# Expert weights addressed through registers by TensorE and ScalarE in a mixture-of-experts stage, in place of VectorE's copy

**Profiler page.** The page is one execution under the profiler, slowest core; times in us unless marked ns, Lnnn a source line. Parts: engine busy times, 40 slices in busy tenths (PEclk is TensorE's granted clock), DMA queues, the critical chain, the costliest instruction groups (busy, mean ns, idle before and its releaser), DMA issues.

```text
span 295.3 us, 7649 instructions
## 1 busy us (share of the span) xinstructions
PE 203.9 (69%) x2718; PEld 181.9 (62%) x2718; DVE 201.9 (68%) x468; ACT 170.7 (58%) x398; POOL 158.7 (54%) x179
## 2 busy tenths in 40 slices
PE   0072677988999996400049999999999999993000
PEld 0062544867888885200039999999999999993000
DVE  3999989685666658400028888888888888881594
ACT  1244616343545444000029999999999999992462
POOL 4273602777777777774005687665555575664000
PEclk9995559997999999555559999999999999999555
DMA  7999970111111111111992111111111111111998
GB/s 201 349 383 261 235 160 2 57 49 55 46 52 49 46 46 48 55 55 54 294 299 79 47 36 44 36 44 44 36 46 36 44 44 36 44 44 42 286 298 265
DMA packets 42017, 32.09 MB, mean 109 GB/s; under 512 B 3730, under 2 KB 39570, under 8 KB 41748
## 3 DMA queue, kind: packets, MB, share of 16 engines
q1 hardware_dynamic: 36500, 22.47, 29.2%
q0 software_dynamic: 4352, 9.05, 9.1%
q10 hardware_dynamic: 1152, 0.40, 0.6%
HBM read 15.91 MB, written 16.01 MB: 108 GB/s over the span
## 4 chain that ended last, share of the span: by engine, by line
POOL 45%; issue 22%; DVE 14%; SPq 8%; DMA 5%; ACT 2%; PE 2%; POOLq 0%; DVEq 0%
POOL y_dram L298 22%; POOL slot_dram L289 22%; DVE xn L516 5%; SPq L324 4%; SPq L337 3%; DMA wraw<-y_dram 2%; DMA xin<-in_x 2%; DVE st L498 1%; PE bank L726 1%; DMA slot_dram<-xs,slot_i 1%; DMA y_dram<-xT,xg 1%; DVE mv L501 1%; DVE took L560 0%; DVE xin L719 0%; ACT wraw L474 0%
## 5 line engine op out<-in xcount | busy, mean ns | idle before, releaser
L298 POOL DMA_INDIRECT y_dram<-xT,xg x72 | 72.8, 1011 | 60.4 <-ACT xT L443 56.2
L289 POOL DMA_INDIRECT slot_dram<-xs,slot_i x64 | 67.1, 1049 | 32.4 <-issue 17.7
L682 DVE COPY xs<-wsets 128x2184 int16 x54 | 39.8, 739 | 33.5 <-SPq L328 27.2
L686 DVE SCALAR_TENSOR_TENSOR xT<-bank,xT 128x512 f16<-128x512 f32 x72 | 49.5, 688 | 13.9 <-ACT xT L437 13.7
L726 PE MATMUL bank<-xT,xs 128*128 128x128 f16 x648 | 45.6, 221 | 0.0
L726 PE MATMUL bank<-xs,xT 128*128 128x128 f16 x648 | 45.1, 219 | 0.1
L437 ACT ACTIVATE xT<-bank 128x512 f16<-128x512 f32 x72 | 43.0, 597 | 1.3 <-PE bank L726 1.2
L423 ACT ACTIVATE xT<-bank 128x256 f16<-128x256 f16 x72 | 26.8, 373 | 27.0 <-PE bank L896 27.0
L896 PE MATMUL bank<-id,xg 128*128 128x128 f16 x144 | 21.1, 224 | 30.6 <-SPq L328 29.7
L726 PEld LDWEIGHTS bank<-xT,xs 128*128 128x128 f16 x648 | 38.6, 99 | 0.2
L726 PEld LDWEIGHTS bank<-xs,xT 128*128 128x128 f16 x648 | 38.4, 98 | 0.4 <-DVE xT L686 0.3
(11 more groups left out here) (151 smaller groups left out, 389.4 us busy)
## 6 DMA issues: line engine op xcount, KB each, us to landing
slot_dram<-xg SPq DMA_DIRECT2D x4, 1188.0 KB, 17.8
xg<-slot_dram SPq DMA_DIRECT2D x8, 528.0 KB, 7.3
wraw<-y_dram SPq DMA_DIRECT2D x16, 256.0 KB, 5.2
xin<-in_x SPq DMA_DIRECT2D x4, 512.0 KB, 6.5
wraw<-in_w1T SPq DMA_DIRECT2D x1, 2048.0 KB, 8.7
wraw<-in_w2T SPq DMA_DIRECT2D x1, 2048.0 KB, 14.1
out<-xin SPq DMA_DIRECT2D x8, 256.0 KB, 3.9
y_dram<-xT,xg POOLq DMA_INDIRECT x72, 2.2
```

Source lines behind the costliest of these rows:

```text
L289: po.indirect_dma_start(out=slot_dram, out_offset=bass.IndirectOffsetOnAxis(ap=slot_i[:, i:i + 1], axis=0), in_=xs[:, j, :], in_offset=Non ...
L298: po.indirect_dma_start(out=y_dram, out_offset=bass.IndirectOffsetOnAxis(ap=xg[:, t, 2 * C:2 * C + 2].bitcast(I32), axis=0), in_=yb[:, t % ...
L682: ve.tensor_copy(wset[u].bitcast(I16), wset_ints[:, ds(e, WSET)]).then_inc(S["set_ready"], 1)
L686: ve.scalar_tensor_tensor(hl[:, u % 2, :], hidden_bank[u][:, :], 0.0, hh[:, u % 2, :], ALU.max, ALU.subtract).then_inc(S["hl_ready"], 1)
```

**Timings so far.**

| | before |
|---|---|
| time, median of 3 runs | 298.15 us (296.86 to 298.33) |
| span of the profiled execution | 295.3 us |
| PE busy | 203.9 us, 69% |
| PEld busy | 181.9 us, 62% |
| DVE busy | 201.9 us, 68% |
| ACT busy | 170.7 us, 58% |
| POOL busy | 158.7 us, 54% |

**Reference program.**

```python
# x is [16, 256, 128]; E = 8 experts, F = 512, K = 2
xn = _layernorm(x, axis=-1)
# attention: q', k' = exp(proj - 0.5*|.|^2), kv = k'^T v, out = q' kv / sum(q')
x_flat = xn.reshape(-1, Cc)
logits = jnp.einsum('tc,ec->te', x_flat, router_w)
probs = jax.nn.softmax(logits, axis=-1)
top_w, top_idx = jax.lax.top_k(probs, K)
top_w = top_w / (jnp.sum(top_w, axis=-1, keepdims=True) + 1e-09)
h = jax.nn.relu(jnp.einsum('tc,efc->tef', x_flat, w1) + b1[None])
y = jnp.einsum('tef,ecf->tec', h, w2) + b2[None]
sel = jnp.take_along_axis(y, top_idx[:, :, None], axis=1)
ffn = jnp.einsum('tkc,tk->tc', sel, top_w)
return x + attention(xn) + ffn
```

**Patch.** VectorE's copy of each tile's weight set and the four buffers go. TensorE and ScalarE load the experts' offsets of four tiles (TensorE five) into registers once in each turn of the loop and address `wsets` through them: TensorE all weight operands of both layers and the bias row of the second, ScalarE the seeding bias, for which a second table of offsets, `eb_i`, is computed. Seeding waits on `hl_ready` of the tile that last used the bank. The eviction of the transposed rows goes from ScalarE to VectorE, ahead of the low part of the tile before.

```diff
--- before.py
+++ after.py
@@ -164,6 +164,7 @@
         cmp_t = sb("cmp_t", [P, NT + 4, E])
         et_f = sb("et_f", [P, NT + 4])
         et_i = sb("et_i", [P, NT + 4], I32)
+        eb_i = sb("eb_i", [P, NT + 4], I32)
 
         q2, k2, qf, kf2 = (xn[:, i, :, :].rearrange("p j c -> p (j c)") for i in range(4))
         vv2, oo2, oT = (sb(f"att{i}", [P, GN]) for i in range(3))
@@ -181,9 +182,6 @@
         hh = free2[:, 1024:1024 + 2 * F].rearrange("p (b f) -> p b f", b=2)
         hl = free2[:, 2048:2048 + 2 * F].rearrange("p (b f) -> p b f", b=2)
         yb = free2[:, 3072:3072 + 8 * C].bitcast(F32).rearrange("p (b c) -> p b c", b=4)
-
-        xs_free = xs[:, :, :].rearrange("p j c -> p (j c)")
-        wset = [free2[:, 4096:4096 + WSET]] + [xs_free[:, i * WSET:(i + 1) * WSET] for i in range(3)]
 
 
         names = """consts rw_in wsmall_in biases_in w1_in w2_in filled
@@ -192,7 +190,7 @@
             logits counts took_ready exp_in exp_out slots_known experts_known dve
             q_proj k_proj q_expo k_expo v_proj kv_sum nums o_trans wo_out
             q_sq k_sq q_feat k_feat v_ready kv_ready o_ready oT_ready acc_ready
-            rows_landed slots_tr slots_ready set_ready banks_set seeded h_ready hh_ready hl_ready y_ready y_out y_free y2_gated
+            rows_landed slots_tr slots_ready banks_set seeded h_ready hh_ready hl_ready y_ready y_out y_free y2_gated
             gates summed stored""".split()
         S = {n: sem(n) for n in names}
         x_in = [sem(f"x_in{i}") for i in range(4)]
@@ -418,18 +416,22 @@
             ac.activation(ex2[:, :], d2[:, :], ACT.Exp, scale=1.0 / RS).then_inc(S["exp_out"], 1)
 
 
-            def rows(t, b):
-                ac.wait_ge(S["slots_tr"], t + 1)
-                ac.activation(xgT[:, b, :, :].rearrange("p s c -> p (s c)"), bank[b][:, 0:P].bitcast(F16),
-                              ACT.Copy).then_inc(S["slots_ready"], 1)
-
-            def seed(t, u, first=False):
-
-                ac.wait_ge(S["set_ready"], t + 1)
+            seed_regs = [ctx.enter_context(ac.register(f"seed_set{i}")) for i in range(4)]
+            b1_flat = wsets[:, :].bitcast(F32)
+
+            def seed_experts(t):
+
+                ac.reg_load(seed_regs, eb_i[0:1, ds(t + 1, 4)])
+                return [ac.snap(x, min_val=0, max_val=(E - 1) * WSET // 2) for x in seed_regs]
+
+            def seed(t, u, e, first=False):
+
                 if first:
                     ac.wait_ge(S["banks_set"], 1 if u < 2 else 2)
+                else:
+                    ac.wait_ge(S["hl_ready"], t - 3)
                 ac.activation(hidden_bank[u][:, :].rearrange("p (f n) -> p f n", f=FC),
-                              wset[u][:, WSET - 2 * FC:].bitcast(F32).unsqueeze(2).to_broadcast([P, FC, P]),
+                              b1_flat[:, ds(e + (WSET // 2 - FC), FC)].unsqueeze(2).to_broadcast([P, FC, P]),
                               ACT.Copy).then_inc(S["seeded"], 1)
 
             def hidden(t, u):
@@ -443,26 +445,33 @@
                 ac.activation(yb[:, u, :], bank[4 + u % 2][:, 0:C], ACT.Copy, scale=1.0 / (WS * WS)).then_inc(S["y_out"], 1)
 
             attended(NG - 1)
-            seed(0, 0, first=True)
-            rows(0, 0)
-            rows(1, 1)
-            seed(1, 1, first=True)
+            ac.wait_ge(S["experts_known"], 2)
+            ac.wait_ge(S["biases_split"], 1)
+            e = seed_experts(0)
+            seed(0, 0, e[0], first=True)
+            seed(1, 1, e[1], first=True)
             hidden(0, 0)
-            for t in range(4):
-                seed(t + 2, (t + 2) % 4, first=(t < 2))
-                rows(t + 2, t % 2)
+            seed(2, 2, e[2], first=True)
+            hidden(1, 1)
+            output(0, 0, wait_free=False)
+            seed(3, 3, e[3], first=True)
+            hidden(2, 2)
+            output(1, 1, wait_free=False)
+            e = seed_experts(4)
+            for t in (2, 3):
+                seed(t + 2, t - 2, e[t - 2])
                 hidden(t + 1, (t + 1) % 4)
                 output(t, t, wait_free=False)
             with ac.Fori(1, NT // 4 - 1) as r:
+                e = seed_experts(r * 4 + 2)
                 for u in range(4):
-                    seed(r * 4 + u + 2, (u + 2) % 4)
-                    rows(r * 4 + u + 2, u % 2)
+                    seed(r * 4 + u + 2, (u + 2) % 4, e[u])
                     hidden(r * 4 + u + 1, (u + 1) % 4)
                     output(r * 4 + u, u)
+            e = seed_experts(NT - 2)
             for t in range(NT - 4, NT):
                 if t + 2 < NT:
-                    seed(t + 2, (t + 2) % 4)
-                    rows(t + 2, t % 2)
+                    seed(t + 2, (t + 2) % 4, e[t + 4 - NT])
                 if t + 1 < NT:
                     hidden(t + 1, (t + 1) % 4)
                 output(t, t % 4)
@@ -649,6 +658,7 @@
                                   iota_t[:, :].unsqueeze(2).to_broadcast([P, NT + 4, E]), ALU.is_le))
             step(ve.tensor_reduce(et_f[:, :], cmp_t[:, :, :], AX.X, ALU.add))
             ve.tensor_scalar(et_i[:, :], et_f[:, :], float(E - 1), float(WSET), ALU.min, ALU.mult).then_inc(S["experts_known"], 1)
+            ve.tensor_scalar(eb_i[:, :], et_f[:, :], float(E - 1), float(WSET // 2), ALU.min, ALU.mult).then_inc(S["experts_known"], 1)
             ve.tensor_tensor(dlt[:, :, :], lg[:, :, :], m1[:, :].unsqueeze(2).to_broadcast([P, NJ, E]), ALU.subtract).then_inc(S["exp_in"], 1)
             ve.tensor_tensor(d2[:, :], m2[:, :], m1[:, :], ALU.subtract).then_inc(S["exp_in"], 1)
             with ve.Fori(2, NG) as g:
@@ -668,45 +678,27 @@
             ve.sem_inc(S["gates"], 1)
 
 
-            regs = [ctx.enter_context(ve.register(f"set{i}")) for i in range(4)]
-
-            def load_experts(r):
-
-                ve.reg_load(regs, et_i[0:1, ds(r * 4, 4)])
-                return [ve.snap(x, min_val=0, max_val=(E - 1) * WSET) for x in regs]
-
-            def fetch_set(t, u, e, wait_used=True):
-                if wait_used:
-                    ve.wait_ge(S["y_ready"], t - 3)
-
-                ve.tensor_copy(wset[u].bitcast(I16), wset_ints[:, ds(e, WSET)]).then_inc(S["set_ready"], 1)
+            def rows(t, b):
+                ve.wait_ge(S["slots_tr"], t + 1)
+                ve.tensor_copy(xgT[:, b, :, :].rearrange("p s c -> p (s c)"),
+                               bank[b][:, 0:P].bitcast(F16)).then_inc(S["slots_ready"], 1)
 
             def low(t, u):
                 ve.wait_ge(S["hh_ready"], t + 1)
                 ve.scalar_tensor_tensor(hl[:, u % 2, :], hidden_bank[u][:, :], 0.0, hh[:, u % 2, :], ALU.max, ALU.subtract).then_inc(S["hl_ready"], 1)
 
-            def four_tiles(r, first=False):
-                e = load_experts(r + 1)
+            rows(0, 0)
+            rows(1, 1)
+            low(0, 0)
+            with ve.Fori(0, NT // 4 - 1) as r:
                 for u in range(4):
-                    t = r * 4 + u
-                    fetch_set(t + 3, (u + 3) % 4, e[u], wait_used=not (first and u == 0))
-                    low(t + 1, (u + 1) % 4)
-
-            ve.wait_ge(S["experts_known"], 1)
-            e = load_experts(0)
-            fetch_set(0, 0, e[1], wait_used=False)
-
-            ve.wait_ge(S["rows_landed"], 2)
-            fetch_set(1, 1, e[2], wait_used=False)
-            fetch_set(2, 2, e[3], wait_used=False)
-            low(0, 0)
-            four_tiles(0, first=True)
-            with ve.Fori(1, NT // 4 - 1) as r:
-                four_tiles(r)
-            e = load_experts(NT // 4)
-            fetch_set(NT - 1, 3, e[0])
-            for u in range(1, 4):
-                low(NT - 4 + u, u)
+                    rows(r * 4 + u + 2, u % 2)
+                    low(r * 4 + u + 1, (u + 1) % 4)
+            for u in range(4):
+                if u < 2:
+                    rows(NT - 4 + u + 2, u)
+                if u < 3:
+                    low(NT - 4 + u + 1, u + 1)
 
 
             for g in range(NG):
@@ -896,41 +888,49 @@
                     m = pe.transpose(o[:, s * P:(s + 1) * P], xg[:, ds(t, 1), s * C:(s + 1) * C].rearrange("p a c -> p (a c)"), id16[:, :])
                 m.then_inc(S["slots_tr"], 1)
 
-            def layer1(t, u):
+            def layer1(t, u, e):
                 pe.wait_ge(S["slots_ready"], t + 1)
                 pe.wait_ge(S["seeded"], t + 1)
                 for c in range(FC):
                     o = hidden_bank[u][:, c * P:(c + 1) * P]
-                    h, l = (wset[u][:, s * F + c * P:s * F + (c + 1) * P] for s in range(2))
+                    h, l = (wsets[:, ds(e + (s * F + c * P), P)] for s in range(2))
                     mm(o, h, xgT[:, u % 2, 0, :])
                     mm(o, h, xgT[:, u % 2, 1, :])
                     m = mm(o, l, xgT[:, u % 2, 0, :], stop=(c == FC - 1))
                 m.then_inc(S["h_ready"], 1)
 
-            def layer2(t, u, first=False):
+            def layer2(t, u, e, first=False):
                 b = u % 2
```

(25 more changed lines are left out.)

**Effect.** Run time went up by 35.5%.

The changed kernel takes 403.36 us (median of 4 runs, 402.29 to 404.36) against 298.24 us for the kernel before (4 runs, 296.86 to 298.42): ratio 1.3546, 95% interval 1.3482 to 1.361, slower by 105 us. The profiled execution has a span of 401.6 us.

A forecast was written before the change was run, and what follows sets the result against it. The prediction took TensorE to bound the expert stage and added 4 us for the loop turns and 2 us for register operands to 298.15 us, so 304 us, range 292 to 332.

The forecast's parts named there:

- The bound: Expert stage: TensorE sets the period, transposes of successive tiles 1.51 us apart; relieving VectorE and ScalarE alone buys nothing.
- The direction: Whole kernel: slower at chance 0.57, same 0.12, faster 0.31, with the added time in TensorE's register work.
- The price of the addresses: Expert tiles: 25 of 27 matmuls take an operand from a register, 0.03 us a tile, 2 us over 72 tiles.
- the case in which all showed: Expert tiles: if all 25 addresses showed, a tile would gain more than 0.8 us and the kernel 60 us.
- The turn: Four-tile loop turn: TensorE's five-register load adds 0.5 us, less 0.27 us of lead, about 0.25 us; some 4 us over 17.
- The lead from ScalarE: Expert stage: rectified hidden rows come perhaps 0.27 us earlier, so TensorE's sequencer reaches the loop turn sooner.

**Why the prediction was wrong.**

The main cause of the loss is work of TensorE's sequencer. Each distinct weight address taken from a register became an instruction of its own ahead of its matmul, which only the sequencer works on: 17 a tile, 1224 records in the trace for 72 tiles. A tile went from 1.51 to about 2.6 us. With the table load made only once and these 17 instructions kept, the kernel took 380.22 us against 296.27 us before: 84 us. The load of five registers in every loop turn, 1.24 us on TensorE's sequencer, is the rest: taking it out gave back 23.1 us of 403.4 us. TensorE's part of the change, put alone on the kernel before, took 404.11 us.

**The bound: right.** The prediction took TensorE as what bounds the expert stage, 1.51 us a tile, and said that relieving VectorE and ScalarE would not move that period. With TensorE's operands at fixed addresses and the rest of the change in place the tiles within a loop turn were again 1.51 to 1.60 us apart.

**The direction: right, through the right part.** It looked for the loss in the added register work on TensorE, and that is where it was, though it summed that work to 6 us and 105 us came.

**The price of the addresses: the step that failed.** The prediction put 0.03 us a tile on 25 register operands, 2 us in all, and held 60 us for the case in which all showed. Measured: 1.1 us a tile, 84 us. It counted operands where addresses count: with all 25 operands at one register address a tile the kernel took 322.29 us, tiles 1.51 us apart. And it took the price from two places that hide or blur it. One was the attention loop, where a pair of weight loads takes 0.15 us. The compiled stream shows 8 address operations there among 16 matmuls, and then 12 matmuls that make no new address, behind wide matmuls; its sequencer has time to run ahead. The other was the pair of transposes behind the loop turn, 0.22 instead of 0.15 us. That 0.07 us belongs to one step, from one load to the next: the spacing goes from 0.056 to 0.124 us with an address instruction in between. The prediction took it as the price of two addresses and so had half of it. The expert layers show the same step over and over: in the changed kernel's output layer twelve loads with eight new addresses take 1.18 us where they took 0.71 us. A tile has 19 such steps, 17 for the weights and 2 for the transposes, and 19 x 0.124 = 2.36 us is most of its 2.63 us.

**Why the price isn't a straight line.** With the output layer at fixed addresses, 8 addresses a tile left, the kernel took 335.88 us, 13.6 us more than with one. With 17 it took 67.5 us more again, 0.10 us a tile for each of the last nine. The array, the part of TensorE that does the matmuls, needs 1.51 us a tile. While the sequencer needs less, its work mostly hides behind matmuls; beyond that each further address adds nearly its whole step of 0.124 us, and not the 0.07 us by which it lengthens one gap. The prediction asked only whether the lead would hide the work at a turn, and not whether a whole tile's sequencer work fits into a whole tile's array time. The Trainium skill, Advanced Engine Details and Errata, section Sequencer and Instruction Queues, describes this order: engine instructions are pushed into a queue, and a control instruction is executed by the sequencer itself. The trace agrees: with eight addresses ahead of a fixed-address output layer the twelve loads took 0.73 to 0.81 us once there was lead, and 0.96 us right behind the turn, where there was none.

**The turn: mis-sized.** The prediction put 0.25 us net on TensorE's loop turn for the load, from VectorE's turn, in which loading four registers took part of 1.10 us. VectorE's load is 344 ns (median, four registers), TensorE's 1238 ns (five), and removing it gave 23.1 us over 17 loop turns, 1.36 us each. A price read on one engine was carried to another.

**The lead from ScalarE: not there, rather a loss.** The prediction counted 0.27 us of lead for TensorE at each turn. With TensorE at fixed addresses the rest of the change made the kernel 4.0% slower (interval 3.4% to 4.7%), 307.55 us. By the trace ScalarE's own load, 937 ns at each turn, delays the seeding of the hidden bank and TensorE stands 12.4 us for it. That this load and not the new order is the cause is read from the trace, where the same seed follows at once in the middle of a turn; no run separates it. In the changed kernel these 11 us do not show as extra: TensorE's part alone already gave 404.11 us, and ScalarE's load runs beside TensorE's.

**The clock.** It fell from 1.00 to 0.85 of 2.4 GHz in the stage, with TensorE idle 1.84 us at each turn. It isn't the cause: without the load in each turn the clock is 1.00 and a tile still takes 2.62 us. The whole return of 1.36 us a turn is little more than the load's own 1.24 us. Nor is it the fetching of a longer program: the page after lists 14 packets of instructions, the page before 13.

**What to carry to other kernels.**

Before moving an address from a copied buffer to a register, count distinct addresses in the stretch, not operands, and ask whether the sequencer's whole work for it fits into the engine's time. Here a tile of 27 matmuls of 128 columns, 0.056 us apart, had room for about 8 new addresses. Each of the next nine cost 0.10 us a tile, so 0.7 us of VectorE copying that nobody waited for was cheaper than 17 addresses on the engine that sets the period. Operands that shared one address cost nothing more, and the price of a register load must be read on the engine that will make it.

**What the runs showed of the hardware.**

- An instruction that makes a new address is a record of 46 ns (median) on TensorE's sequencer, and the next weight load starts 0.124 us after the one before instead of 0.056 us, unless the sequencer is ahead of the engine.
- Loading registers from a table in SBUF costs very differently by engine: TensorE 1238 ns for five, ScalarE 937 ns for four, VectorE 344 ns for four, about 248, 234 and 86 ns a register. The Trainium skill, Runtime: NRT & Kernel Launch, section Instruction fetch mechanics, gives about 200 ns a register for TENSOR_LOAD, of the runtime's own loads from HBM. For these loads from SBUF TensorE and ScalarE are near it, and VectorE is at less than half.
- Matmuls whose operands come through a register that already holds the address ran at the bare rate: twelve weight loads in 0.71 us, as with fixed addresses.
- With 17 addresses a tile TensorE still reads as 70% busy on the page (281.3 us), although the same 2718 matmuls made 203.9 us before. A matmul's record lasts about 0.25 us (245 and 249 ns in the two layers), longer than the 0.124 us to the next one, so the gaps between them don't show. Here the busy time rose with the same count of matmuls because of the issue of instructions, not because of more work.
